# Attention with two softmaxes: the projections' three-way split moves to ScalarE and Pool

## What was changed

- From the seventh split on, ScalarE copies the bank whole to SBUF, then casts it to the high part; Pool subtracts the high part from the copy, and later the mid part from the rest. VectorE takes no part. The mid and low part of a split come after the high part of the next one.
- A q, k or v job is issued as two events ("begin" and "job"), between which the search may put maxima. Maxima may stand between any events.
- The ends of the similarity: VectorE's maxima per row are put on a diagonal, a matmul with ones spreads them to all partitions, and VectorE reduces them, where Pool's all-reduce did this before.
- Each operand load signals its main part and its rest apart; the maxima wait for the main part alone.
- Job order: six value jobs alternate with the six later causal splits; the mean follows them. The third operand load comes with the third class split; the masks are stored after the last split. Estimates of the search are changed.

```diff
+DIRECT = FIRST
...
-JOBS = (splits_of(CAUSAL)[:FIRST] + similarity_jobs(2) + VALUE_JOBS[:1] + similarity_jobs(3) + VALUE_JOBS[1:]
-        + splits_of(CAUSAL)[FIRST:FIRST + 2] + [("mean",)] + splits_of(CAUSAL)[FIRST + 2:] + splits_of(CLASS))
+def alternating(splits, values):
+    return [job for pair in zip(splits, values) for job in pair]
+
+
+JOBS = (splits_of(CAUSAL)[:FIRST] + similarity_jobs(2) + VALUE_JOBS[:1] + similarity_jobs(3) + VALUE_JOBS[1:2]
+        + alternating(splits_of(CAUSAL)[FIRST:], VALUE_JOBS[2:]) + [("mean",)] + splits_of(CLASS))
+IN_HALVES = [job[0] in ("k", "q", "v") for job in JOBS]
...
+SPLIT_RING, REST_RING, WHOLE_RING = 4, 2, 2
...
+def split_from_bank(nc, act, spl, s, bank, bank_free):
+
+    x = s - DIRECT
+    if x >= WHOLE_RING:
+        act.wait_ge(spl["rest_pooled"], x - WHOLE_RING + 1)
+    nc.scalar.copy(spl["whole"][:, x % WHOLE_RING, :], bank).then_inc(spl["whole_made"], 1)
+    act.wait_ge(spl["stored"][s % SPLIT_RING], 32 * (s // SPLIT_RING))
+    nc.scalar.copy(split_place(spl, s, 0), bank).then_inc(bank_free, 1)
+
+
+def split_rest_pooled(nc, pool, spl, s, bank_free, turns):
+
+    x = s - DIRECT
+    pool.wait_ge(spl["low_made"], s - REST_RING + 1)
+    pool.wait_ge(spl["whole_made"], x + 1)
+    pool.wait_ge(bank_free, turns)
+    nc.gpsimd.tensor_tensor(spl["rest"][:, s % REST_RING, :], spl["whole"][:, x % WHOLE_RING, :],
+                            split_place(spl, s, 0), ALU.subtract).then_inc(spl["rest_pooled"], 1)
...
-ITEMS_FROM = 14
...
-                    nc.gpsimd.partition_all_reduce(both[:, :], ends[:, :], P, bass.bass_isa.ReduceOp.max)\
-                      .then_inc(ends_shared, 1)
...
+                elif kind == "spread":
+                    pe.wait_ge(ends_apart, 2)
+                    nc.tensor.matmul(slots[:, event[1] % SLOTS, 0:2 * H], const["ones"][0:H, :],
+                                     apart[:, :, :].rearrange("p e h -> p (e h)"), start=True, stop=True)\
+                      .then_inc(slot_made, 1)
...
+                            split_from_bank(nc, act, spl, s, bank, job_free[JOB_BANKS[x]])
+                            if s > DIRECT:
+                                split_mid(nc, act, spl, s - 1)
...
+                            split_rest_pooled(nc, pool, spl, s, job_free[JOB_BANKS[x]], JOB_TURNS[x] + 1)
+                            if s > DIRECT:
+                                split_low(nc, pool, spl, s - 1)
```

More of the change, by code:

```diff
@@ L498, in load, with main_loads, rest_loads @@
     half, g, buf = n // GPB, n % GPB, n % BUFS
-    kt, qt, loaded = ops["kt"][buf], ops["qt"][buf], ops["loaded"][buf]
+    kt, qt = ops["kt"][buf], ops["qt"][buf]
     m, pair = divmod(g, GPB // KC)
     heads = slice(pair * HG // 2, (pair + 1) * HG // 2)
[L502 to L517, removed]
+    for part, loaded in ((0, ops["main_loaded"][buf]), (1, ops["rest_loaded"][buf])):
+        for par in range(2):
+            for which, dst in (("k", kt), ("q", qt)):
+                for run in RUNS[which]:
+                    if part_of_run(run) == part:
+                        sp.dma_start(of_part(dst[run_rows(par, run), :, :], part),
+                                     run_parts(parts[which][half][m], run, par, heads)).then_inc(loaded, 16)
+            if half == CLASS and part == 0:
+                at = HALF * par + MASK_ROW
+                for dst, src, n_rows, n_t in ((kt, masks["k"], 2, T), (qt, masks["q"], 2 + OWN, TQ)):
+                    sp.dma_start(of_part(dst[at:at + n_rows, :, :], 0),
+                                 src.unsqueeze(1).broadcast_to([n_rows, HG // 2, n_t])).then_inc(loaded, 16)
+def main_loads(n):
+    return sum(16 * 2 * (4 + 2 * (m // GPB == CLASS)) for m in range(n % BUFS, n + 1, BUFS))
+def rest_loads(n):
+    return 16 * 2 * 2 * len(range(n % BUFS, n + 1, BUFS))
 def operands(nc, ctx):
@@ L528, in operands @@
         "qr_exp": sb("qr_exp", [P, H // 2, 2, 2, REG_COLS]),
-        "loaded": [ctx.enter_context(nc.semaphore(f"ops_loaded{p}")) for p in range(BUFS)],
+        "main_loaded": [ctx.enter_context(nc.semaphore(f"ops_main_loaded{p}")) for p in range(BUFS)],
+        "rest_loaded": [ctx.enter_context(nc.semaphore(f"ops_rest_loaded{p}")) for p in range(BUFS)],
     }
@@ L570, in splitting, with project_tokens @@
         "rest": room[:, at:at + REST_RING * QB].rearrange("p (s t) -> p s t", t=QB),
+        "whole": ctx.enter_context(nc.sbuf_tensor("spl_whole", [P, WHOLE_RING, QB], F32)),
         "high_made": sem("high_made"), "rest_made": sem("rest_made"), "mid_made": sem("mid_made"),
+        "whole_made": sem("whole_made"), "rest_pooled": sem("rest_pooled"),
         "low_made": sem("low_made"), "stored": [sem(f"stored{s}") for s in range(SPLIT_RING)],
     }
-def project_tokens(nc, const, xn_t, similar, job, out):
+def project_tokens(nc, const, xn_t, similar, job, out, half=None):
+    halves = range(2) if half is None else (half,)
     if job[0] == "v":
-        for t in range(2):
+        for t in halves:
             for k in range(KC):
@@ L597, in project_tokens @@
         return mm
-    which, half, m, tb = job
-    w = const["w_a" if half == CAUSAL else "w_f"]
+    which, kind, m, tb = job
+    w = const["w_a" if kind == CAUSAL else "w_f"]
     at = C * (which == "k") + m * P
-    for k in range(KC):
+    for k in halves:
         if which == "k":
@@ L612, in copy_values, with split_place @@
     return nc.scalar.copy(v_f[:, at:at + 2, :, 0:D], bank.rearrange("p (t h d) -> p t h d", t=2, d=D))
+def split_place(spl, s, part):
+    return spl["split"][:, s % SPLIT_RING, part_place(SPLITS[s][0], part), :]
 def split_high(nc, act, spl, s, bank):
[L616 to L619, removed]
+    nc.scalar.copy(split_place(spl, s, 0), bank).then_inc(spl["high_made"], 1)
 def split_rest(nc, dve, spl, s, bank):
@@ L625, in split_rest, with split_mid @@
         dve.wait_ge(spl["low_made"], s - REST_RING + 1)
-    high = part_place(SPLITS[s][0], 0)
-    nc.vector.tensor_tensor(spl["rest"][:, s % REST_RING, :], bank, spl["split"][:, s % SPLIT_RING, high, :],
+    nc.vector.tensor_tensor(spl["rest"][:, s % REST_RING, :], bank, split_place(spl, s, 0),
                             ALU.subtract).then_inc(spl["rest_made"], 1)
[L631 to L635, removed]
+def split_from_bank(nc, act, spl, s, bank, bank_free):
[12 more added lines that the diff above has]
+                            split_place(spl, s, 0), ALU.subtract).then_inc(spl["rest_pooled"], 1)
+def split_mid(nc, act, spl, s):
+    if s < DIRECT:
+        act.wait_ge(spl["rest_made"], s + 1)
+    else:
+        act.wait_ge(spl["rest_pooled"], s - DIRECT + 1)
+    nc.scalar.copy(split_place(spl, s, 1), spl["rest"][:, s % REST_RING, :]).then_inc(spl["mid_made"], 1)
 def split_low(nc, pool, spl, s):
     pool.wait_ge(spl["mid_made"], s + 1)
-    low = part_place(SPLITS[s][0], 2)
-    nc.gpsimd.tensor_tensor(spl["split"][:, s % SPLIT_RING, low, :], spl["rest"][:, s % REST_RING, :],
-                            spl["split"][:, s % SPLIT_RING, 1, :], ALU.subtract).then_inc(spl["low_made"], 1)
+    nc.gpsimd.tensor_tensor(split_place(spl, s, 2), spl["rest"][:, s % REST_RING, :], split_place(spl, s, 1),
+                            ALU.subtract).then_inc(spl["low_made"], 1)
 def store_parts(sp, spl, s, parts):
@@ L660 @@
 FIN_ORDER = (1, 2, 3, 0, 4, 5, 6, 7)
-ITEMS_FROM = 14
-EVENT_COST = {"edges": 2.4, "ends": 1.2, "classes": 1.9, "key_classes": 2.1, "query_classes": 1.4}
+EVENT_COST = {"edges": 2.4, "ends": 1.7, "classes": 1.9, "key_classes": 2.1, "query_classes": 1.4}
 FULL, ROWS_TILED, COLS_TILED = 0, 1, 2
 SWITCH, DRAIN, RELEASE = 0.105, 0.17, 0.05
-LOADING, TURNING, STORING = 12.0, 7.5, 2.3
+LOADING, TURNING, STORING = 9.0, 7.5, 3.1
 WIDTH_OF_SEARCH = 24
@@ L690 @@
     low_made: tuple = ()
+    rest_pooled: tuple = ()
     loaded: dict = field(default_factory=dict)
@@ L761, in attend_plan @@
     stream.append(("turn_max", turn))
[L763 to L766, removed]
+    after = {SPLITS[FIRST - 1]: [("load", 0)], ("x", 11, 1): [("dots2",)], VALUE_JOBS[0]: [("norms2",)],
+             ("x", 15, 1): [("dots3",)], VALUE_JOBS[1]: [("norms3",), ("terms",), ("reuse",)],
+             ("mean",): [("edges",)], SPLITS[CAUSAL_SPLITS]: [("ends",)], SPLITS[CAUSAL_SPLITS + 1]: [("spread",)],
+             SPLITS[CAUSAL_SPLITS + 2]: [("load", 2), ("classes",)], SPLITS[CAUSAL_SPLITS + 4]: [("key_classes",)],
+             SPLITS[CAUSAL_SPLITS + 5]: [("query_classes",)], SPLITS[-1]: [("flush",)]}
     main = []
     for job in range(len(JOBS)):
+        if IN_HALVES[job]:
+            main.append(("begin", job))
         main.append(("job", job))
-        main += [(name,) for name in after.get(JOBS[job], ())]
+        main += after.get(JOBS[job], [])
     last_unit = len(units) - 1
@@ L820, in put_job @@
         pace.emit("job", x)
-        us = 1.73 if job in SPLIT_NUMBER or job[0] == "v" else 0.87 if job[0] == "x" else 0.45
-        made = pace.matmuls(FULL, us, pace.banks[bank])
```

(157 more changed lines are left out.)

1 line of the change is left out of this document (removed).

## The program it belongs to

```python
xn = layernorm(x)                                        # x: 4 x 2048 x 256, 16 heads of 16
out = x + shaped_attention(xn) + ffn(xn)
# shaped_attention: q, k = xn @ W_attn.T; values are xn itself
#   y = (beta * softmax(causal(q k^T / 4)) + alpha * I - gamma * row_mean_mask) @ v
# ffn: q, k, v = xn @ W_qkv
#   sim = mean over heads of cos(q_guide, q[:, 5:]);  sim = (sim - min) / (max - min);  pos = sim > 0.9
#   a token attends to the keys of its own class (pos or not pos) and to 5 register tokens
#   register rows are the average of both classes;  out @ W_proj + b_proj
```

## Baseline

| what | value |
|---|---|
| time, median of 3 | 816.97 us (816.54 to 817.37) |
| profiled execution | 818.25 us, span of its slowest core 816.5 us |
| TensorE (PE) busy | 749.0 us, 92% |
| VectorE (DVE) busy | 632.9 us, 78% |
| ScalarE (ACT) busy | 463.7 us, 57% |
| Pool busy | 62.1 us |

### Profiler output for the unedited kernel

One profiled execution on the slowest core, in us unless ns is written; L12 is line 12 of the kernel. 1 busy time (PEld: TensorE's weight loads), 2 busy tenths in 40 slices (PEclk: granted clock), 3 DMA queues, 4 the chain that ended last, 5 costly groups with the idle time before them and its releaser, 6 DMA issues.

```text
span 816.5 us, 15651 instructions; the slowest of 8 cores (807.9 to 816.5 us)
## 1 busy us (share of the span) xinstructions
PE 749.0 (92%) x6462; PEld 262.0 (32%) x6462; DVE 632.9 (78%) x1167; ACT 463.7 (57%) x575; POOL 62.1 (8%) x61
## 2 busy tenths in 40 slices
PE   5889979848869999999999999999999999999997
PEld 2346424412323343332332323222322223222333
DVE  3994026784749989899999999999999999999012
ACT  1151312201547766667777676876777667767773
POOL 0561101001520000000000000000000000000000
PEclk9999989857979999999999999999999999999999
DMA  8722731810768061080340700061000000000000
GB/s 259 264 104 37 182 53 30 138 40 20 183 154 116 2 104 16 3 123 1 55 69 2 123 1 2 2 98 25 2 2 2 2 2 2 1 1 1 3 20 33
DMA packets 27168, 46.51 MB, mean 57 GB/s; under 512 B 6392, under 2 KB 17152, under 8 KB 26968
## 3 DMA queue, kind: packets, MB, share of 16 engines
q1 hardware_dynamic: 27096, 45.50, 27.3%
HBM read 32.48 MB, written 10.51 MB: 53 GB/s over the span
## 4 chain that ended last, share of the span: by engine, by line
PE 70%; DVE 10%; ACT 4%; DMA 3%; issue 2%; SPq 1%; POOL 1%; ACTq 0%; DVEq 0%
PE att_o_ps L1279 23%; PE att_score L1247 18%; PE att_slot L1182 14%; DVE att_part_max L1439 7%; ACT prob L1365 3%; PE att_score L606 3%; PE att_score L589 2%; PE att_score L583 2%; DMA ops_qt<-q_parts 1%; PE att_slot L1325 1%; PE att_slot L1315 1%; DVE prob L627 1%; PE att_slot L1191 1%; PE att_slot L1207 1%; DMA k_parts<-prob 1%
## 5 line engine op out<-in xcount | busy, mean ns | idle before, releaser
L1439 DVE TENSOR_REDUCE att_part_max<-att_slot 128x1 f32<-128x512 f32 (+1 forms) x832 | 506.4, 663 | 64.1 <-PE att_slot L1191 36.8
L1365 ACT ACTIVATE prob<-att_score 128x1024 f32<-128x1024 f32 (+1 forms) x452 | 395.5, 929 | 160.0 <-PE att_score L1247 132.9
L1247 PE MATMUL att_score<-ops_qt,ops_kt 60*128 60x512 bf16 (+7 forms) x1792 | 224.7, 357 | 3.1 <-ACTq L633 1.1
L1182 PE MATMUL att_slot<-ops_kt,ops_qt 58*128 58x512 bf16 (+1 forms) x832 | 162.7, 388 | 43.8 <-DVE att_part_max L1439 37.8
L1279 PE MATMUL att_o_ps<-prob,v_f 128*17 128x512 f32 x1024 | 135.1, 598 | 0.0
L1182 PEld LDWEIGHTS att_slot<-ops_kt,ops_qt 58*128 58x128 bf16 x832 | 40.2, 93 | 256.0 <-DVE att_part_max L1439 236.9
L1247 PEld LDWEIGHTS att_score<-ops_qt,ops_kt 60*128 60x128 bf16 (+1 forms) x1792 | 77.1, 95 | 95.9 <-ACT prob L1365 41.2
L1279 PE MATMUL att_o_ps<-prob,v_a 128*17 128x512 f32 (+3 forms) x768 | 80.6, 491 | 0.0
L619 ACT CAST prob<-att_score 128x512 bf16<-128x512 f32 x24 | 14.0, 583 | 60.8 <-PE att_score L606 49.8
L627 DVE TENSOR_TENSOR prob<-att_score,prob 128x512 f32<-128x512 f32 x24 | 16.6, 690 | 34.0 <-ACT prob L619 28.4
L332 PE MATMUL cls_bank<-ops_kt,w_p 128*128 128x512 f32 x64 | 32.8, 670 | 5.6 <-DMA ops_kt<-in_x_t 4.6
(11 more groups left out here) (154 smaller groups left out, 440.6 us busy)
## 6 DMA issues: line engine op xcount, KB each, us to landing
ops_kt<-in_x_t SPq DMA_DIRECT2D x16, 512.0 KB, 6.6
k_parts<-prob SPq DMA_DIRECT2D x32, 192.0 KB, 3.1
ops_kt<-k_parts SPq DMA_DIRECT2D x16, 384.0 KB
ops_kt<-k_parts SPq DMA_DIRECT2D x16, 256.0 KB
q_parts<-prob SPq DMA_DIRECT2D x16, 192.0 KB, 3.0
ops_qt<-q_parts SPq DMA_DIRECT2D x16, 192.0 KB
prob<-in_x_own SPq DMA_DIRECT2D x1, 2048.0 KB, 14.1
ops_kt<-k_parts SPq DMA_DIRECT2D x16, 128.0 KB
```

Of the source, the lines that this page charges most:

```text
L1182: mm = nc.tensor.matmul(slots[:, (k + par) % SLOTS, 0:w], qt[n % BUFS][rows, 2 * a, q0:q0 + P], kt[n % BUFS][rows, 2 * a, kb * QB:kb * QB ...
L1247: mm = nc.tensor.matmul(pair[:, par, lo:QB], kt[n % BUFS][rows, 2 * a + part, j * P:(j + 1) * P], qt[n % BUFS][rows, 2 * a + part, i * QB ...
L1365: nc.scalar.activation(prob[:, s % PRING, heads, lo:QB], score[:, banks, lo:QB], ACT.Exp, scale=SCALE).then_inc(exp_done, 1)
L1439: nc.vector.tensor_reduce(maxima[:, par, a, t, kb:kb + 1], slots[:, (k + par) % SLOTS, 0:w], AX.X, ALU.max).then_inc(slot_used, 1)
```

## Expected

TensorE was taken to carry the kernel later on, so time won before the attention would last: 17 us idle filled, 6 us clock and 1 us loads, together about 24 us, to 793 us, range 780 to 809 us.

## On the chip

New time over old: 0.9913, so faster.

The changed kernel takes 810.16 us against 817.05 us, medians of five runs each; the ratio is 0.9913 (95% interval 0.9895 to 0.9931). That is 7 us faster, where 24 us were forecast.

The account below looks back on a forecast made before the run.

Parts of the forecast that it names:

- 17 of 24.3 us idle filled: From 160 to 240 us, ahead of the attention, TensorE idles 24.3 us; 17 us of that were counted as filled.
- Two-part loads and the earlier third load give 1 us: Operand loads: signalling them in two parts and issuing the third earlier were to save 1 us together.
- A higher clock, 6 us: From 160 to 240 us, TensorE's 55.7 us of work at mean clock 0.78; half of 12 us counted, 6 us.
- Pool's 42 us are enough: Later splits: two Pool subtractions each, 1168 ns apiece, need 42 us for 18 splits, less than the stretch's 80 us.
- The forecast's contrary case: Pool's chain, stores waiting behind it, ScalarE blocked: 4.5 us a split, about 822 us; slower by over 0.2% given 0.08.
- The all-reduce's hole goes: Maximum over partitions: leaves Pool, with its 5.36 us hole, for one small matmul and a reduction.
- VectorE has room to spare, and time won ahead of the attention is time won at the end: Last 66 us: TensorE busy 60.88 us, VectorE only 13.10 us, so TensorE time won before the attention lasts.

## Looking back

### Why the prediction was wrong

**Main cause.** The prediction's 17 us of filled idle time on TensorE did not come, because the change let the stores of the later splits meet two operand loads of twelve transfers each on the one queue that SyncE issues. The new job order brought the splits forward into the second load, which is issued from about 147 us as before, and the third load was moved from 242 us to 188 us, between the stores. Two stores stood right behind a load and landed 10.7 and 11.2 us after their issue, where the median is 3.3 us. The ring of four buffers that hold split results until they are stored was then full, and ScalarE's cast to the high part, Pool and, through the unfreed banks, TensorE stopped; ScalarE waited 23.1 us for stores. Shown by moving those issues alone: with the third load issued late the kernel took 802.0 us, with the second load spread in twos between stores (and SyncE's wait for the constant rows behind the first store) 798.3 us, with both 791.1 us and 0.4 us of ScalarE's waits left, against 810.2 us for the change as made.

**"17 of 24.3 us idle filled": the step that failed.** Of the idle time from 160 to 240 us, 3.1 us went on the slowest cores. The forecast put the holes down to VectorE and the all-reduce, and those waits did shrink: TensorE's matmuls for the maxima waited 27.3 us for VectorE from 95 to 245 us before, and 6.6 us after. It did not ask which loads the earlier splits would meet in SyncE's queue, and put the wait behind them at nothing. With both loads moved, 14.3 us of idle time went in that stretch, part of which is attention by then.

**"Two-part loads and the earlier third load give 1 us": wrong in sign for the load.** Issued early, the third load cost 8.2 us. Its first maximum comes only at about 274 us on a core of the changed kernel, and the first of the second load at about 207 us, so neither load was needed ahead of the stores. What the two-part loads bought was not run.

**"A higher clock, 6 us": mis-sized.** The mean granted clock of that stretch rose from 0.78 to 0.81 on the slowest cores, and from 0.77 to 0.87 as the median over the cores. By the forecast's own working, half of what the busy time would gain, that is an estimate of 1 to 3 us. With both loads moved the slowest core had 0.91. Where TensorE stood idle, as from 160 to 180 us with 12.42 us busy, the granted clock was 0.72, a mix of the levels of 1.2 and 2.4 GHz.

**"Pool's 42 us are enough": held.** The subtractions took 1165 and 1199 ns, 2.35 us a split when fed. The forecast's contrary case named stores behind Pool's chain and ScalarE blocked in order; the stores did block ScalarE, but it was loads in the queue, not Pool, that held them, and the time stayed below that of before.

**"The all-reduce's hole goes": held.** A hole of 5.36 us ahead of Pool's maximum over partitions became 0.14 us ahead of the matmul that replaced it.

**"VectorE has room to spare, and time won ahead of the attention is time won at the end": half true.** The fifth exponential, the first that waits until all splits are stored, began 16.5 us earlier; the end came 8.0 us earlier. All five kernels with the change's event list or a near one take 575 to 578 us from there to the end, against 569.5 us before, whatever the stalls do. The forecast read VectorE's room from the last 66 us, when the maxima are done. In the body of the attention the kernel before shows little (TensorE, weight loads, VectorE, ScalarE, Pool, granted clock, DMA share, GB/s):

```profile
320.00:420.00 100.00, 97.58 (x1115) 35.60 (x1113) 92.37 (x173) 69.91 (x97) 2.18 (x3) 1.00 0.34 51
420.00:520.00 100.00, 97.12 (x1026) 29.56 (x1022) 95.37 (x170) 70.21 (x82) 1.45 (x2) 1.00 0.17 26
520.00:620.00 100.00, 98.03 (x967) 27.62 (x967) 96.13 (x174) 73.12 (x78) 0.00 (x0) 1.00 0.17 26
```

VectorE is busy 92 to 96% there, and TensorE's busy time fell to 95.30, 96.53 and 95.99 us in the changed kernel. As medians over the cores, 100 reductions to row maxima instead of 103 were made when the fifth exponential began, and TensorE's idle time from there to the end rose from 19.5 to 25.3 us. From 385 to 460 us of the changed kernel TensorE waited 3.4 us for VectorE's maxima and 2.1 us, once, for the turned maxima to land. That VectorE's smaller head start is the cause was read from the traces, not tried by a run.

**The forecast of 793 us** is close to the 791.1 us with both loads moved, but by luck, with other terms: 39 us won before the attention and 8 us paid back, where the forecast had 24 us and nothing.

The Trainium skill, page "DMA: Bandwidth & Descriptors", section "Queues, rings and completion order", states that descriptors are consumed in ring order on each DMA engine. The trace agrees: a store behind twelve transfers landed after 10.74 us, and with the third load issued late and the second in twos between stores ScalarE's wait for stores fell to 0.4 us. The load's bytes also kept the 16 DMA engines full meanwhile, so the runs do not show whether a store from another queue would have landed sooner.

### What to carry to other kernels

Before moving a load forward, read what stands behind it in the same queue, and before moving work forward, read which loads its stores will then meet: a transfer that frees a buffer must not be issued behind bulk loads that nobody needs yet. Issue the bulk late, or a few transfers at a time between the urgent ones; a deeper ring, sized by the landing time with the bulk ahead, was not tried here. A wait of the issuing engine can hold up the transfers behind it too: here a store that was ready at 141.6 us was issued at 153.4 us, after SyncE's wait of 6.0 us for constant rows and the issues of one load. When work is moved off a busy engine, follow each new wait to the end of its chain, DMA issue order included, and read whether an engine has room in the stretch that must use it, not at the end.

### What was not expected of the hardware

A store of the same size took 3.3 us from issue to landing in the median and 10.7 to 11.2 us behind one operand load. Over stretches of 20 us the DMA share was only 0.49 to 0.85, but in the 11.5 and 11.8 us that these two stores took it was 1.02 and 1.05: with the load ahead the 16 engines were full, and the longer averages hide it. Issued two transfers at a time between stores, with the third load late, the same second load left ScalarE 0.4 us of waits for stores: from 140 to 180 us TensorE was busy 37.5 of 40 us, against 31.2 us, at a DMA share of 0.71 and 0.69 in the two halves.
